# A new division of the first weight split, a one-operation turn bound, and a branch hint in TensorE's loop

### What does this kernel compute?

```python
def _gn(v, G=32, eps=1e-05):                 # group norm over 32 channels and all pixels
    g = v.reshape(B_, G, C_ // G, H_, W_)
    return ((g - mean(g)) / jnp.sqrt(var(g) + eps)).reshape(v.shape)

def _L0_conv_ref(fea, W, b):                 # fea (4, 1024, 48, 48)
    Wm = W[:, :, 4, 0]                       # 1024 x 1024
    def step(carry, x):
        new = relu(einsum('oc,ncw->now', Wm, carry) + b) + x
        return (new, new)
    xs = jnp.moveaxis(fea, 2, 0)             # rows
    _, ys = scan(step, xs[0], xs[1:])        # 47 steps down
    down = concatenate([xs[:1], ys])
    _, ys2 = scan(step, down[-1], down[:-1], reverse=True)   # 47 steps up
    return jnp.moveaxis(concatenate([ys2, down[-1:]]), 0, 2)

x = x + _L0_conv_ref(_gn(x), W, b)
```

### Which lines change?

Slabs 1 and 3 of the weights are no longer scaled in place: ScalarE writes their `w_hi` straight from the raw slab, and VectorE, between its statistics of the own rows, takes their `w_lo`; GpSimd takes the other six. ScalarE has three far channels instead of two (1, 3, 5), and the two square roots of the weight norms stand after its second far channel instead of after its last. VectorE forms the Gram maxima before far channel 4 instead of 5. The first warm batch has 24 products, released by the second channel's moments, instead of 20 by the third's. The bound at the turn multiplies by a gain formed ahead. TensorE's loop is built with a branch hint.

```diff
-WARM = ((20, 3), (4, K), (10, K))
+WARM = ((24, 2), (4, K), (10, K))
...
-ACT_FAR = (3, 4)
+ACT_FAR = (1, 3, 5)
+DVE_LOW = (1, 3)
+POOL_LOW = tuple(k for k in range(K) if k not in DVE_LOW)
...
-GRAM_BEFORE, LINE_AT = 5, 6
+GRAM_BEFORE, LINE_AT = 4, 4
...
-            for k in range(K):
+            for n, k in enumerate(POOL_LOW):
                 pool.wait_ge(w_hi_ready, k + 1)
-                pool.wait_ge(w_scaled, k + 1)
+                pool.wait_ge(w_scaled, n + 1)
                 pool.tensor_tensor(w_lo[:, k, :], w_raw[:, k, :], w_hi[:, k, :], ALU.subtract).then_inc(w_lo_ready, 1)
...
 def next_bound(j):
                 pool.wait_ge(root_ready, j)
+                gain = scales[:, j, GAIN:GAIN + 1]
...
-                    keep_norm(j)
-                    pool.wait_ge(norm_known, j)
-                    pool.tensor_scalar(turn_add[:, :], norms[:, j:j + 1], w_gain[:, :], turn_base[:, :], ALU.mult, ALU.add).then_inc(turn_known, 1)
-                    pool.wait_ge(turn_known, 1)
-                    more = turn_add[:, :]
+                    pool.wait_ge(turn_known, 2)
+                    gain, more = turn_gain[:, :], turn_add[:, :]
...
+            def turn_gains():
+                j = ROWS_SEEN - 1
+                pool.tensor_scalar(turn_gain[:, :], scales[:, j, UNSIGMA:UNSIGMA + 1], w_gain[:, :], scales[:, j, GAIN:GAIN + 1], ALU.mult, ALU.add
+                                   ).then_inc(turn_known, 1)
+                pool.tensor_scalar(turn_add[:, :], bias_norm[:, :], w_gain[:, :], turn_base[:, :], ALU.mult, ALU.add).then_inc(turn_known, 1)
...
             for k in range(K):
+                if k in DVE_LOW:
+                    act.activation(w_hi[:, k, :], w_raw[:, k, :], ACT.Copy, scale=scale[:, :]).then_inc(w_hi_ready, 1)
+                    continue
...
                 act.wait_ge(far_squared, n + 1)
-            act.wait_ge(tallies_summed, 1)
-            act.activation(w_norm[:, 0:2], tally_sum, ACT.Sqrt).then_inc(w_norm_ready, 1)
-            act.wait_ge(gain_spread_ready, 1)
-            act.activation(w_norm[:, 2:3], gain_spread, ACT.Sqrt).then_inc(w_norm_ready, 1)
+                if n == 1:
+                    act.wait_ge(tallies_summed, 1)
+                    act.activation(w_norm[:, 0:2], tally_sum, ACT.Sqrt).then_inc(w_norm_ready, 1)
+                    act.wait_ge(gain_spread_ready, 1)
+                    act.activation(w_norm[:, 2:3], gain_spread, ACT.Sqrt).then_inc(w_norm_ready, 1)
...
 (VectorE, own rows)
+                if n < len(DVE_LOW):
+                    k = DVE_LOW[n]
+                    dve.wait_ge(w_hi_ready, k + 1)
+                    dve.scalar_tensor_tensor(out=w_lo[:, k, :], in0=w_raw[:, k, :], scalar=scale[:, :], in1=w_hi[:, k, :], op0=ALU.mult,
+                                             op1=ALU.subtract).then_inc(w_lo_ready, 1)
...
 (VectorE, far channels)
+                    if n == 0 and k == K - 2:
+                        for k_act in ACT_FAR[:-1]:
+                            channel_moments(k_act)
                     if n == 1 and k == K - 1:
-                        for k_act in ACT_FAR:
-                            channel_moments(k_act)
+                        channel_moments(ACT_FAR[-1])
...
-            with nc.Fori(0, SEGMENTS - 2, engines=[mybir.EngineType.PE]):
+            with nc.Fori(0, SEGMENTS - 2, engines=[mybir.EngineType.PE], hint_back_edge=True):
```

More of the change, by code:

```diff
@@ L139, in build @@
         turn_base = sb("turn_base", [P, 1])
+        turn_gain = sb("turn_gain", [P, 1])
         turn_add = sb("turn_add", [P, 1])
@@ L422, in next_bound @@
                 elif j == ROWS_SEEN - 1:
-                    keep_norm(j)
-                    pool.wait_ge(norm_known, j)
-                    pool.tensor_scalar(turn_add[:, :], norms[:, j:j + 1], w_gain[:, :], turn_base[:, :], ALU.mult, ALU.add).then_inc(turn_known, 1)
-                    pool.wait_ge(turn_known, 1)
-                    more = turn_add[:, :]
+                    pool.wait_ge(turn_known, 2)
+                    gain, more = turn_gain[:, :], turn_add[:, :]
                 else:
                     more = up_add[:, DOWN - 1 - j:DOWN - j]
-                pool.tensor_scalar(bound[:, j + 1:j + 2], roots[:, j % 2:j % 2 + 1], scales[:, j, GAIN:GAIN + 1], more, ALU.mult, ALU.add
+                pool.tensor_scalar(bound[:, j + 1:j + 2], roots[:, j % 2:j % 2 + 1], gain, more, ALU.mult, ALU.add
                                    ).then_inc(bound_ready, 1)
+                if j == ROWS_SEEN - 1:
+                    keep_norm(j)
+            def turn_gains():
[3 more added lines that the diff above has]
+                pool.tensor_scalar(turn_add[:, :], bias_norm[:, :], w_gain[:, :], turn_base[:, :], ALU.mult, ALU.add).then_inc(turn_known, 1)
             def row_bounds():
+                pool.wait_ge(norm_known, ROWS_SEEN - 1)
                 pool.tensor_scalar(up_far[:, :], norms[:, 0:ROWS_SEEN - 1], w_gain[:, :], up_base[:, :], ALU.mult, ALU.add).then_inc(up_step, 1)
@@ L484, in _ @@
                     scale_rstd(segment(t + 1))
+                if t % 2 == 0 and segment(t + 1) == ROWS_SEEN - 1:
+                    turn_gains()
                 if t == DOWN - 1:
@@ L522, in _ @@
             for k in range(K):
+                if k in DVE_LOW:
+                    act.activation(w_hi[:, k, :], w_raw[:, k, :], ACT.Copy, scale=scale[:, :]).then_inc(w_hi_ready, 1)
+                    continue
                 act.activation(w_raw[:, k, :], w_raw[:, k, :], ACT.Copy, scale=scale[:, :]).then_inc(w_scaled, 1)
-                act.wait_ge(w_scaled, k + 1)
+                act.wait_ge(w_scaled, POOL_LOW.index(k) + 1)
                 act.activation(w_hi[:, k, :], w_raw[:, k, :], ACT.Copy).then_inc(w_hi_ready, 1)
-                if k == 1:
+                if k == 2:
                     place_bias(0)
```

### What does the profiler show before the change?

One profiled execution on the slowest core, in us unless ns is written; L12 is line 12 of the kernel. 1 busy time (PEld: TensorE's weight loads), 2 busy tenths in 40 slices (PEclk: granted clock), 3 DMA queues, 4 the chain that ended last, 5 costly groups with the idle time before them and its releaser, 6 DMA issues.

```text
span 363.5 us, 27691 instructions; the slowest of 8 cores (360.6 to 363.5 us)
## 1 busy us (share of the span) xinstructions
PE 325.3 (89%) x12197; PEld 319.1 (88%) x12197; DVE 316.8 (87%) x1449; ACT 210.1 (58%) x643; POOL 130.9 (36%) x336
## 2 busy tenths in 40 slices
PE   0024599999999999999999999999999999999996
PEld 0013379999999999999999999999999999999995
DVE  1768888998999989999898899999999999989996
ACT  2049915565656656566565665656656566566662
POOL 2029635334343343433434423232232322323220
PEclk9999999999999999999999999999999999999999
DMA  6999900000000000000000001001101001110011
GB/s 188 330 341 330 310 5 5 2 1 0 1 1 0 1 1 0 1 1 0 1 0 0 3 32 33 32 22 33 33 32 33 22 32 34 33 33 22 32 34 34
DMA packets 10109, 18.64 MB, mean 51 GB/s; under 512 B 1248, under 2 KB 7776, under 8 KB 9696
## 3 DMA queue, kind: packets, MB, share of 16 engines
q1 hardware_dynamic: 9936, 18.35, 15.4%
q10 hardware_dynamic: 144, 0.00, 0.0%
HBM read 13.64 MB, written 4.72 MB: 50 GB/s over the span
## 4 chain that ended last, share of the span: by engine, by line
PE 47%; DVE 30%; DMA 8%; POOL 5%; issue 5%; SPq 3%; ACT 0%; DVEq 0%; POOLq 0%
PE bank L824 34%; PE bank_last L824 11%; DMA far<-x_far 8%; DVE total L710 8%; DVE rows L717 8%; DVE parts L678 8%; DVE centred L736 4%; POOL added L454 3%; PE bank L799 2%; DVE parts L698 2%; SPq L321 1%; SPq L315 1%; POOL scales L371 1%; SPq L318 1%; DVE powers L703 0%
## 5 line engine op out<-in xcount | busy, mean ns | idle before, releaser
L824 PE MATMUL bank<-parts,w_lo 128*128 128x48 f16 x4512 | 237.3, 183 | 1.0 <-issue 0.6
L824 PE MATMUL bank<-parts,w_hi 128*128 128x48 f16 x4512 | 237.0, 183 | 0.0
L824 PEld LDWEIGHTS bank<-parts,w_lo 128*128 128x128 f16 x4512 | 192.9, 96 | 1.2 <-issue 0.7
L824 PEld LDWEIGHTS bank<-parts,w_hi 128*128 128x128 f16 x4512 | 192.5, 96 | 0.0
L824 PE MATMUL bank_last<-parts,w_lo 128*128 128x48 f16 x1504 | 86.3, 183 | 0.0
L710 DVE TENSOR_REDUCE total<-bank 128x48 f32<-128x96 f32 x282 | 71.0, 252 | 16.1 <-PE bank L824 16.0
L824 PE MATMUL bank_last<-parts,w_hi 128*128 128x48 f16 x1504 | 81.0, 183 | 0.0
L824 PEld LDWEIGHTS bank_last<-parts,w_hi 128*128 128x128 f16 x1504 | 64.4, 96 | 0.0
L824 PEld LDWEIGHTS bank_last<-parts,w_lo 128*128 128x128 f16 x1504 | 64.3, 96 | 0.0
L517 ACT ACTIVATE bank_last<-seeds,scales 128x96 f32<-128x96 f32 x94 | 32.3, 343 | 42.4 <-DVE total L710 42.4
L510 ACT ACTIVATE bank<-seeds,scales 128x288 f32<-128x288 f32 x94 | 46.4, 493 | 10.1 <-POOL scales L371 10.1
(11 more groups left out here) (136 smaller groups left out, 352.3 us busy)
## 6 DMA issues: line engine op xcount, KB each, us to landing
x<-x_own SPq DMA_DIRECT2D x3, 1536.0 KB, 21.3
out<-x SPq DMA_DIRECT2D x48, 96.0 KB, 1.7
w_raw<-w_t SPq DMA_DIRECT2D x8, 512.0 KB, 10.4
far<-x_far SPq DMA_DIRECT2D x7, 576.0 KB, 29.4
far<-x_far SPq DMA_DIRECT2D x3, 192.0 KB, 18.8
bias_sb<-bias ACTq DMA_DIRECT2D x1, 4.0 KB, 5.7
```

Of the source, the lines that this page charges most:

```text
L824: return pe.matmul(acc(t, o), weights(w, o, k), moving(t, k), start=False, stop=(w is w_hi and k == K - 1 and o == BOUNDS[group_of(o) + 1] ...
```

### How long did it take before?

| | |
|---|---|
| time, median of 3 (range) | 364.26 us (363.69 to 365.51) |
| profiled execution, its time / span of the slowest core | 365.4 us / 363.5 us |
| granted TensorE clock, mean | 1.00 on all cores |
| busy: TensorE matmul, VectorE, ScalarE, GpSimd | 89%, 87%, 58%, 36% |
| last `w_hi` slab (ScalarE, L525) | 39.31 to 40.37 us |
| Gram maxima and tallies (VectorE, L626 to L630) | 41.07 to 42.62 us |
| last far row statistics (VectorE, L640) begin to wait for a load | until 43.61 us |
| product that gives the means (TensorE, L812) begins | 49.40 us |
| first product of step 0 (TensorE, L824) | 53.49 us |
| scaling one slab (L523) / rounding one (L525), ScalarE | 1.13 / 1.06 us |
| instruction queue q14 in the whole execution | 24 packets, 0.20 MB |

### What was predicted before the run?

TensorE bounds the kernel once the steps run; before them, the chain of moments, means, variance and first state. 364.3 + 3.7 + 0.6 - 0.5 - 0.5 = 367.6 us, stated as 367.2, range 364.8 to 368.7.

### What happened to the run time?

Change in run time: +3.0%.

The changed kernel takes 375.99 us (median of 5 runs, 374.96 to 376.24) against 364.91 us (median of 5) for the kernel before: the ratio is 1.0303, with a 95% interval of 1.0285 to 1.032. That is 11.1 us longer, where 3 us longer had been forecast. The profiled execution has a span of 374.3 us on its slowest core, 363.5 us before.

A forecast was written before the change was run, and what follows sets the result against it.

The forecast's parts named there:

- what the hint can do in a turn: Top of TensorE's loop: at most 0.07 us times 46, 3.2 us, to win; counted as a gain of 0.5 us.
- The order in the preparation: Before the steps: ScalarE's third far channel waits for the spread gain behind the warm batch; steps start 3.7 us later.
- The Gram product and its tallies: In the preparation: ScalarE saves two scaling passes of 1.13 us, so these come about 1 us earlier, warm batch near 43.1.
- the batch: TensorE's first warm batch in the preparation: 24 products take 5.3 us, where 20 took 4.43, ending near 48.4.
- the clock: TensorE's first products, after idling some 4 us, may run at its lower clock: 0.6 us, an estimate.
- the turn of the walk: Where the walk turns: the one-operation bound removes TensorE's only stall there, 0.5 us.

### Why was the prediction wrong?

The main cause is the branch hint. It was counted as a gain of 0.5 us and is a loss of 6.4 to 6.9 us. Added alone to the kernel before it gave 372.02 us against 365.7; taken alone from the changed kernel it gave 369.49 us where the ratios put the changed kernel 6.9 us higher.

- **The step that failed: what the hint can do in a turn.** The prediction read the gap at the top of a turn, 0.17 us where groups of four products usually start 0.10 apart, as the most the hint could win, and took its cost as nothing. (The row it read is the first return to the top; the steady gap is 0.145 us, so at most 2 us were to be won, and not 3.2.) The gap grew to 0.24 and 0.31 us by turns, the turn from 6.49 to 6.63 us, 6.2 us over the 46 turns. TensorE bounds the steps, so nothing absorbs it. With the same hint moved between the two steps of the turn, the gap was 0.16 us and the kernel took 366.66 us: what costs is the hint at the place to which the branch has just gone back. On entering the loop, where no branch was taken back, the same hint cost nothing (groups 0.10 us apart). That TensorE has no products queued behind the branch is argued from these contrasts; no view shows the queue, and no run puts another instruction there.
- **Missed as well: the end of the loop.** The branch is taken 45 times and not taken once. About 2 us of products after the last turn TensorE stood for 0.9 to 1.4 us, on every core of each kernel with the hint, at its top or in its middle, and on none without it. The loads of instructions tell what it waits for. In each kernel without the hint, a 16 KiB packet of instructions moved on queue q8 within 0.6 us of the top of the second turn, and none more until the loop had ended. In each with the hint that packet is missing. The next came 0.8 to 1.4 us behind the loop, and TensorE went on 1.3 to 1.6 us after it had landed. The wait stands 92 products behind the loop with the hint added to the kernel before, and 88 with four more warm products ahead of the loop, so it belongs to a place in the instruction stream. Why the hint keeps the block behind the loop from being loaded early isn't shown.
- **The evidence that there was little to win was in hand.** The prediction counted the instruction packets of q14, 24 in all, whose packets of 8 KiB come all through the span; those that go with TensorE's loop are the five of q8. They say the same: in the kernel before none comes between 65.3 and 359.4 us, so the body isn't loaded anew each turn. Only the first pass waits for its code: on four of the eight cores TensorE stood 0.5 to 0.8 us in it (0.55 us up to 63.05 us on the slowest core), 1.3 to 1.5 us behind a q8 packet. With the hint cores still did, the slowest for 0.70 us. The prediction used such evidence to make the gain small, and should have asked what an instruction in that spot costs. The Trainium skill, Runtime: NRT & Kernel Launch, section Instruction fetch mechanics, says that a taken branch whose target isn't in the current window of two 16 KiB pages stalls for a fetch, and gives TensorE room for 2048 instructions. The body has 256 products and 256 weight loads besides its waits and its branch, by that section's 256 instructions a page more than two pages, and yet no such stall stood at the turns, 0.145 us a top. The trace goes with the room for 2048 instructions and not with the two pages.
- **The order in the preparation came as forecast, in part by luck.** The prediction said that ScalarE would wait for a product behind the 24 warm ones before its third far channel, and that the steps would start 3.7 us later. ScalarE's root came at 48.90 (49.0 forecast), channel 5 was done at 51.69 (51.8), the means' product began at 52.79, and the first product of step 0 was 3.3 us later on the slowest core, 3.5 us in the median of the cores. With ScalarE's two square roots alone put back behind its last channel, the kernel took 370.91 us against a changed kernel 5.5 us higher. Two smaller steps missed and cancelled. The Gram product and its tallies were to come about 1 us earlier. The product's last part came 2.9 us earlier (37.89 against 40.83), but VectorE had the tallies only 0.1 us earlier (42.53 against 42.62), so the warm batch began at 43.59 and not at 43.1. And the batch took 4.96 us and not 5.3, as its last products ran at the full rate (0.11 us each instead of 0.21).
- **Right in size: the clock.** 0.6 us was estimated for products at the lower clock, with no row behind it. The granted clock stood at 0.50 (1.2 GHz) after TensorE's wait of 3.93 us, and nine groups started 0.16 us apart instead of 0.10, 0.5 us. The Trainium skill, TensorE: Matmul & The Clock Gate, section What's actually happening, says that the throttled state is the default and activity releases it; the trace agrees, 0.50 after the wait and 1.00 again from 58.3 us.
- **Right: the turn of the walk.** The 0.5 us that TensorE waited where the walk turns is gone. Without the hint and with the roots late, the rest of the change is worth 1.2 us: 364.1 us against 365.51.

So the sum was 364.3 + 3.7 + 0.6 - 0.5 - 0.5 = 367.6, and its terms before the last held within 0.4 us. With the last one as measured on the slowest core, +6.2 and +1.4 in place of -0.5, it is 375.7; with the 6.9 us that taking the hint away gave, it is 375.0.

### What carries over to other kernels?

A branch hint is an instruction and a bet. At the top of a loop whose engine bounds the kernel it cost each turn here (0.14 us of 6.49), and it made the way out of the loop wait (0.9 to 1.4 us). Before adding one, look for a wait at the top of the turns, and for instruction packets while the loop runs. Here the groups at the top started within 0.05 us of the usual pace, no packet came, and there were at most 2 us to win. In the middle of the body all but 0.015 us a turn of its cost was hidden, but the wait behind the loop stayed, and the kernel was still 1.3 us slower than without a hint. When an engine's small operation is moved ahead of a long one, follow what that small operation waits for in the other engine's program order: here it stood behind 5 us of products that nobody reads.

### What was not expected of the hardware?

A gap alternates between 0.24 and 0.31 us from one turn to the next through the whole loop with the hint at the top, on all eight cores; with the hint in the middle of the body it is a steady 0.16. No run here says why.

The view of the granted clock isn't borne out by durations in the preparation. In the kernel before ten warm products of 256 columns took 2.29 us (51.16 to 53.45) under a clock shown as 1.00; in the changed kernel ten took the same 2.29 us under 0.50; and with the roots put back they took 1.25 us. The durations say that in the kernel before TensorE reached the full rate only about when its first step began (groups 0.10 us apart from 53.64), which that view doesn't show.
